# Last q rows copied straight within SBUF, denominators reordered, first variance and projection products moved

### What does this kernel compute?

```python
def relu_linear_att(qkv):          # groups of 24 channels: 8 q, 8 k, 8 v
    q = relu(qkv[:, :, :DIM]); k = relu(qkv[:, :, DIM:2 * DIM])
    v = concatenate([qkv[:, :, 2 * DIM:], ones], axis=2)
    vk = einsum('bgdn,bgen->bgde', v, k)
    out = einsum('bgde,bgen->bgdn', vk, q)
    return out[:, :, :DIM] / (out[:, :, DIM:] + EPS)

qkv = conv2d(layernorm(x), w_qkv)                    # 1 x 1
agg = conv2d(conv2d(qkv, w_dw, groups=768), w_pw, groups=96)
out = conv2d(relu_linear_att(concatenate([qkv, agg], axis=1)), w_proj)
x = x + batch_norm(out)                              # then the experts
```

### Which lines change?

In `image`, `fold(1)` (the projection weight's products) moves from the middle of the last convolution to after `den(0)`, and `den(0)` moves ahead of it and of `out`, which on ScalarE is the bias work of the first tile. The first `var` moves from the end of step 0 to step 1, after `attend(1)`. The last pair of q results is copied from `qe` to its rows in SBUF by two transfers, without the DRAM buffer; pairs 4 to 6 are read back with one transfer. The first denominators take the row sets 0, 1 and 2 for both parities first, and the set 3, to which the last pair belongs, at the end.

```diff
@@ image
-        if t + 1 == NCHUNK:
-            ph["fold"](1)
...
+    ph["den"](0)
+    ph["fold"](1)
     ph["out"]()
-    ph["den"](0)
     ph["recip"](0)
     for s in range(NT + 3):
...
             ph["attend"](s)
+        if more and s == 1:
+            ph["var"](0)
...
-        if more and s < NT:
+        if more and 1 <= s < NT:
             ph["var"](s)
@@ one_image, SyncE
-                for p in range(NPAIR):
+                for p in range(NPAIR - 1):
                     q_away(NCHUNK - 1, p)
                     if p == 0:
                         q_back(0, 0, NPAIR - 1)
                     if p == 4:
                         q_back(1, 0, 3)
-                    if p == 6:
-                        q_back(1, 4, 5)
-                q_back(1, 6, 7)
+                q_back(1, 4, NPAIR - 2)
+                hold(sp, v_out[(NPAIR - 1) % 2], b * 24 + 25)
+                for i in range(2):
+                    g = NG - 2 + i
+                    sp.dma_start(qr[3][8 * g:8 * g + 8, :].rearrange("p (s n) -> p s n", s=POS), qe[:, 2 + i, :])\
+                        .then_inc((q_in[1], qe_out[1])[i], 16)
@@ dens, TensorE
-                    for par in range(2):
-                        for c in range(4):
+                    there, late_ = ((0, 1, 2), (3,)) if r == 0 else ((0, 1, 2, 3), ())
+                    for par, c in [(i, c) for cs in (there, late_) for i in range(2) for c in cs]:
                             if r == 0 and par == 0 and c >= 2:
+                                if c == 3:
+                                    pe.wait_ge(qe_out[1], b * 128 + 144)
                                 pe.wait_ge(q_in[c - 2], (b * (1, 3)[c - 2] + (1, 3)[c - 2]) * 16)
```

### What does the profiler show before the change?

How to read it: one execution, slowest core, us unless ns; L and a number is a source line. 1 busy time by engine, 2 the same in 40 slices (tenths; PEclk the granted TensorE clock), 3 DMA queues, 4 the chain that set the end, 5 groups by cost and what they waited for, 6 DMA issues and landing times. The chain is left out here.

```text
span 6176.2 us, 99194 instructions
## 1 busy us (share of the span) xinstructions
PE 5446.0 (88%) x33508; PEld 4500.6 (73%) x33508; DVE 3524.0 (57%) x5687; ACT 2851.0 (46%) x4642; POOL 2316.6 (38%) x1883
## 2 busy tenths in 40 slices
PE   6979898898998989889899898987999999999975
PEld 4766676776676777677667677766888888888864
DVE  4546556555654655655565465555666666666652
ACT  2333343433443333343343334435666766666642
POOL 1331331332333144143233314323555555555550
PEclk9989999998999999999999999998999999999987
DMA  5862323324323233332432323333444444444329
GB/s 171 242 184 96 121 96 124 118 81 136 126 99 127 94 117 108 116 115 81 136 118 99 127 92 105 112 101 123 148 151 160 151 149 160 159 145 139 116 87 408
DMA packets 481573, 824.37 MB, mean 133 GB/s; under 512 B 53181, under 2 KB 342022, under 8 KB 479104
## 3 DMA queue, kind: packets, MB, share of 16 engines
q1 hardware_dynamic: 424064, 698.98, 34.5%
q0 software_dynamic: 39680, 86.67, 4.3%
q10 hardware_dynamic: 17408, 33.56, 1.4%
HBM read 510.92 MB, written 331.11 MB: 136 GB/s over the span
## 5 line engine op out<-in xcount | busy, mean ns | idle before, releaser
L553 POOL TENSOR_TENSOR toep<-dwt,pwt 128x512 f32<-128x512 f32 x512 | 666.2, 1308 | 1005.4 <-PE V L698 942.9
L1402 PE MATMUL H<-rowt,w 128*128 128x512 f32 x3408 | 838.5, 403 | 67.3 <-ACT hid L1471 59.2
L1414 PE MATMUL Y<-w,hid 128*128 128x256 f32 x6816 | 819.9, 280 | 0.0
L1402 PEld LDWEIGHTS H<-rowt,w 128*128 128x128 f32 x3408 | 646.3, 192 | 236.9 <-ACT hid L1471 77.5
L1414 PEld LDWEIGHTS Y<-w,hid 128*128 128x128 f32 x6816 | 807.5, 188 | 0.1
L698 PE MATMUL V<-conv_hi_a,toep_hi_a 128*128 128x256 f32 x2048 | 623.0, 304 | 131.3 <-issue 79.4
L643 PE MATMUL G<-xn,wq 128*128 128x512 f32 x1536 | 676.2, 597 | 11.5 <-ACT xn L885 10.1
L698 PE MATMUL V<-conv_in,toep_hi_a 128*128 128x256 f32 x2048 | 596.6, 291 | 0.0
L643 PEld LDWEIGHTS G<-xn,wq 128*128 128x128 f32 x1536 | 287.9, 191 | 353.6 <-issue 337.8
L698 PEld LDWEIGHTS V<-conv_hi_a,toep_hi_a 128*128 128x128 f32 x2048 | 396.6, 194 | 163.7 <-issue 155.0
L1534 DVE TENSOR_TENSOR hid<-act_out,hid 128x512 fp32r<-128x512 f32 x568 | 371.4, 689 | 137.3 <-ACT hid L1471 137.0
(11 more groups left out here) (205 smaller groups left out, 11699.5 us busy)
## 6 DMA issues: line engine op xcount, KB each, us to landing
spill<-grid SPq DMA_DIRECT2D x192, 578.0 KB, 2.8
conv_in<-spill SPq DMA_DIRECT2D x384, 289.0 KB, 5.0
w1s<-in_w SPq DMA_DIRECT2D x71, 1024.0 KB
w2s<-in_w SPq DMA_DIRECT2D x71, 1024.0 KB, 6.0
xt<-in_x SPq DMA_DIRECT2D x128, 512.0 KB, 3.8
slots<-q SPq DMA_DIRECT2D x81, 536.0 KB, 10.3
rows<-slots SPq DMA_DIRECT2D x71, 536.0 KB, 3.6
q_rows<-qe SPq DMA_DIRECT2D x128, 256.0 KB, 2.3
```

The costliest lines, as they stand in the source:

```text
L553: nc.gpsimd.tensor_tensor(matrices(n // 2)[0][:, n % 2, :, :].rearrange("p q (c s) -> p q c s", c=8), dwt[:, t_ % 2, g, :].rearrange("p (q ...
L1402: last = mm(Hb[f % 4][:, :], w1[par][hw][:, k, 128 * f:128 * f + 128], rowt[par][hx][:, k, :], start=k + hw + hx == 0, stop=k + hw == 2)
L1414: last = mm(Yb[i][:, 256 * (j % 2):256 * (j % 2) + 256], hid[par][hh][:, f, 128 * j:128 * j + 128], w2[par][hw][:, f, :], start=f + hh + h ...
```

### What were the times without the change?

| What | Value |
|---|---|
| Time, median of 3 runs | 6171.96 us (6165.91 to 6177.81) |
| Profiled execution: own time, span | 6178.0 us, 6176.2 us |
| TensorE matmul (PE) busy | 5446.0 us, 88% of the span |
| TensorE weight load (PEld) busy | 4500.6 us, 73% |
| VectorE (DVE) busy | 3524.0 us, 57% |
| ScalarE (ACT) busy | 2851.0 us, 46% |
| GpSimd (POOL) busy | 2316.6 us, 38% |
| Mean granted TensorE clock, share of full | 0.952 |

### What was predicted before the run?

The prediction took the serial chain between each image's last convolution and its attention as the place to gain: 3.7 plus 1.2 is 4.9 us, times eight images 39 us, 6172 less 39 given as about 6131 us, range 6104 to 6158.

### What happened to the run time?

About level: a run takes 0.30% more time than it did.

The changed kernel is slower: 6190.53 us (median of 8 runs, 6184.37 to 6199.16) against 6174.70 us for the kernel before in the same comparison. The ratio is 1.0030, with a 95% interval of 1.0020 to 1.0041; 0.3% of 6175 us is about 18 us.

What follows compares the result with a forecast made beforehand.

Steps and rivals of the forecast that it cites:

- one hop between SBUF addresses: Between last convolution and attention: the last q pair, copied directly, lands at 972.3 instead of 975.98, 3.7 us earlier per image.
- The start of the copies: In the sync queue after the convolution: copies go out behind the read awaiting pair 6's store, at 966.8 to 968.0.
- The eviction ahead of the bias work: After the first denominators: their eviction no longer waits behind 2.72 us of ScalarE bias work, gaining 1.2 us per image.
- The weight's products under the reciprocal: After the first denominators on TensorE: the projection weight's products fall under the reciprocal and cost nothing there.
- The first variance: After the second attention step: frees TensorE of a 3.43 us wait, but 0.65 us of products precede the next mean.
- what the convolution gains by losing the weight's products: In the last convolution: a gain given no size of its own, set against the 0.65 us ahead of the next mean.
- The argument that VectorE orders the stretch: Around the moved first variance: VectorE orders that stretch, so TensorE's freed 3.43 us wait was not counted as gain.
- the way in which it happened: Direct copies in 1 KB pieces take 10 us, land near 977.5; time about 6180 us; slower had chance 0.03.

### Why was the prediction wrong?

**The main cause.** The forecast was a gain of 39 us, most of it (3.7 us per image) from bringing the last q rows back in one hop between SBUF addresses in place of two by way of DRAM. That hop was priced at the 4.7 to 4.9 us that each of the two old hops took. That price was the step that failed. In the changed kernel's second image the hop took 12.5 us from issue to TensorE's going on (975.83 to 988.36), where both old hops together took 9.6 us. The stretch from the end of the last convolution to the denominators of the last rows grew from 10.4 to 14.3 us per image, 4.0 us longer instead of 3.7 us shorter. With the old transfers put back alone (the last pair stored and read, the read ahead of it early again), and the rest of the change kept, the kernel took 6162.15 us, a ratio of 0.9983 to the kernel before instead of 1.0030: the new transfers cost about 29 us.

**Where the hop's time goes.** Of the 11.1 us from issue to the last packet's landing, 4.4 us pass before the first packet, behind a read of 48 rows that the change itself made longer and later; the 256 packets then need 6.7 us. With only 16 rows ahead of them the stretch was 1.6 us shorter, with the next image's loads of x held back it was 1.8 us shorter, with both 3.3 us (11.05 us, 6162.11 us in time, ratio 0.9984). So the two neighbours in the queue make most of the loss against the kernel before. They do not make most of the miss, which is 7.7 us: freed of both, the copies still landed 8.3 us after their issue, 5.4 us of it between their first and last packet, where the same 256 packets stored to DRAM took 2.1 us. The other 4.4 us of the miss are therefore the copies' own, and with both neighbours out of the way the hop still gained nothing.

**What the packets show.** The copy goes from 128 partitions to 8 rows. A read ends with 16 closing packets of 4 bytes, the two copies with 16 together. The Trainium skill, on the page "DMA: Bandwidth & Descriptors", section "Why a DMA increments its semaphore by 16 and not by 1", says that the number of engines is the largest, up to 16, that divides the slowest dimension of both sides, which gives 8 here; the closing packets agree, 16 for two copies. The number of engines alone does not set the pace: cut into copies of 4 rows, with 4 engines each, the same packets took 6.6 us, not twice 5.4. The Trainium skill, page "SBUF — State Buffer", section "Door 1: The DMA port swizzle", puts 8 neighbouring rows on two of 16 ports; an estimate from its 436 GB/s for all 16, for copies that run one after the other, is 4.8 us for 256 KB through two ports and 9.6 us through one. The copies of 8 rows, at 5.4 us, would fit the first; those of 4 rows, at 6.6 us, do not fit the second. The measurement decides, and the limit stays unnamed.

**The start of the copies.** They were forecast to be issued 1.4 to 2.6 us after the convolution's end, behind the store of the pair before; in the second image it was 2.2 us. That was right.

**The eviction ahead of the bias work.** The denominators' eviction was forecast to come 1.2 us sooner per image; measured 1.4 us (5.02 to 3.59 us after the denominators of the last rows begin). That was right too. The weight's products under the reciprocal were forecast to cost nothing there, and did not: from the reciprocal's start to TensorE's division it is 4.6 us in both kernels.

**The first variance.** Moving the next image's first variance was priced at 0.65 us of products ahead of the second mean and set against what the convolution gains by losing the weight's products, so at nothing in sum. That was the second step that failed. The argument that VectorE orders the stretch was right, and so nothing was there to be gained; but the products took 1.08 us at the new place, directly ahead of the mean. With the variance back in its place, on top of the old transfers, the second mean came 1.7 us sooner per image, 12 us in seven (TensorE's part of it took 2.70 us instead of 3.17 us), and the ratio fell from 0.9983 to 0.9963. The convolution's gain can't be seen: from the second mean to the end of the next image's convolution it is 475.3 us before and 474.9 us in the changed kernel, and single images scatter from 472 to 479.

**What was not foreseen in the order.** The weight's products and the second denominators now run on TensorE directly ahead of the first division, in the time of the reciprocal. The division then finds the clock up: its eight passes took 2.25 us where they had taken 3.62 us behind an idle time of 5.05 us (over seven images 2.23 to 2.25 and 3.33 to 3.78 us). This and the earlier eviction, in about equal parts of the timeline (1.5 and 1.4 us per image), make up most of what the order of denominators and products alone is worth, 23 us (ratio 0.9963, interval 0.9947 to 0.9979). The parts are then 29 and 12 us lost and 23 us gained. That they add up to the 18 us measured for the whole change is so by construction, since each is a difference of two ratios in one chain; the timeline, which does not depend on that, gives 17 us for seven images.

The forecast's own sum has a slip of 2 us (6172 less 39 is 6133, not 6131), which changes nothing. It had named the way in which it happened, copies in 1 KB pieces into eight rows at about 10 us, with about 6180 us, but gave slower times a chance of only 0.03. No row that it was worked out from had a price for such a copy, and the range leaned on a hop of another shape.

### What carries over to other kernels?

A hop saved is worth its time only if the hop that stays has a price in some row: a transfer of another shape (few rows on one side, other end points) is a new operation, and until it is measured both outcomes need a real chance. Look at what stands ahead of a transfer in its queue as well as at the transfer; merging or delaying an earlier read there is part of its latency. A wait on an engine that another one orders only moves when work is taken out of it, and the work then lands on the path; idle time in front of a serial step is best filled with work that has to be done anyway, which here also had TensorE's clock up for that step (1.00 granted instead of 0.55 to 0.60).

### What did the runs show of the hardware?

- A copy within SBUF of 128 packets of 1 KB into 8 rows closed with one 4-byte packet per row, read here as one transfer engine per row, and took 0.13 to 0.17 us for a packet (medians); packets of the same size stored to DRAM took 0.046 us. With 4 rows per copy one packet took 0.07 us, so that half the engines lost only a fifth of the pace (5.36 to 6.61 us from first to last packet).
- The issue of one such copy by SyncE's queue took about 0.66 us; that of the store of both copies' pieces, in one transfer, 0.36 us.
- The first division ran at a granted clock of 0.55 to 0.60 behind an idle TensorE in the kernel before, and at 1.00 in the changed one, where the weight's products and denominators ran just ahead of it. The windows of the kernel before (986 to 988 us and 988 to 990 us), then of the changed one (996.5 to 998.5 us and on):

```profile
986.00:988.00 2.00, 1.69 (x4) 1.40 (x5) 0.69 (x2) 0.00 (x0) 0.00 (x0) 0.55 0.00 0
988.00:990.00 2.00, 2.00 (x6) 1.52 (x6) 1.66 (x4) 0.00 (x0) 0.00 (x0) 0.60 0.00 0
```

```profile
996.50:998.50 2.00, 1.43 (x6) 1.05 (x6) 1.18 (x3) 1.18 (x2) 0.00 (x0) 1.00 0.00 0
998.50:1000.50 2.00, 2.00 (x6) 0.97 (x6) 1.82 (x4) 0.00 (x0) 0.00 (x0) 1.00 0.00 0
```
